# The place of the stores in the sync engine's queue, in a quantized feed-forward layer on eight cores

## The edit

In the loop over the jobs, the stores of the output weights, of the gate and of h are issued at the head of an iteration, ahead of the weight load, the value and output weight loads and the load of a stored gate. The stores keep the semaphores that they wait for and that they raise; their own order has changed too, output weights now ahead of gate and h.

```diff
         for j in range(NJ):
+            for n in OW_AT[j - 1] if j else ():
+                if n > NH and n % 2 == 1:
+                    store_oq(oq_due)
+                    oq_due += 1
+            if 1 <= j <= NA:
+                store_sg(j - 1)
+            if j >= NA and JOBS[j - 1][0] == V_:
+                store_h(v_due)
+                v_due += 1
             if j + 7 < NJ:
                 load_w(j + 7)
             for q in VAL_AT[j + 1] if j + 1 < NJ else ():
                 load_vs(q)
             if j == OWS - 2:
                 e.wait_ge(a_vabs, NH)
             for n in OW_AT[j + 1]:
                 load_os(n)
-            if 1 <= j <= NA:
-                store_sg(j - 1)
-            if j >= NA and JOBS[j - 1][0] == V_:
-                store_h(v_due)
-                v_due += 1
             if j >= NA and JOBS[j][0] == G_ and JOBS[j][1] < 2 * NA:
                 load_sg(JOBS[j][1] - NA)
-            for n in OW_AT[j - 1] if j else ():
-                if n > NH and n % 2 == 1:
-                    store_oq(oq_due)
-                    oq_due += 1
```

## The computation

```python
def bit_linear(x, w, b):
    scale_x = 127.0 / clip(max(abs(x), axis=-1), 1e-05)
    x_dq = clip(round(x * scale_x), -128, 127) / scale_x
    gamma_w = clip(mean(abs(w)), 1e-05)
    w_dq = clip(round(w / gamma_w), -1, 1) * gamma_w
    return x_dq @ w_dq.T + b
x = layernorm(u + mixer(u))                   # 2048 features
gate = silu(bit_linear(x, gate_w, gate_b))    # 8192 hidden
val = bit_linear(x, val_w, val_b)
out = layernorm(x + bit_linear(gate * val, out_w, out_b))
```

## Baseline

| | |
|---|---|
| time, median of 3 runs | 3300.76 us (3295.41 to 3311.42) |
| the profiled execution | 3306.29 us, span of its slowest core 3304.8 us |
| spans of the 8 cores | 3276.6 to 3304.8 us |
| TensorE busy | 3001.7 us (91%) |
| VectorE, ScalarE busy | 1260.8 us (38%), 1115.2 us (34%) |
| transfers | 746.94 MB, mean 226 GB/s |
| chain of waits that ended last | TensorE 61%, DMA 24% (sg_scr<-sg 7%, os<-ow 6%, sg<-sg_scr 4%, wst<-gw 4%) |
| VectorE's evictions waiting for gate stores | 371.6 us, 23 times |
| output weight clips waiting for their stores | 133.3 us, 14 times |

### Profiler output for the unedited kernel

How to read it: one execution, slowest core, us unless ns; L and a number is a source line. 1 busy time by engine, 2 the same in 40 slices (tenths; PEclk the granted TensorE clock), 3 DMA queues, 4 the chain that set the end, 5 groups by cost and what they waited for, 6 DMA issues and landing times.

```text
span 3304.8 us, 32894 instructions; the slowest of 8 cores (3276.6 to 3304.8 us)
## 1 busy us (share of the span) xinstructions
PE 3001.7 (91%) x13352; PEld 1398.6 (42%) x13516; DVE 1260.8 (38%) x977; ACT 1115.2 (34%) x867; POOL 73.8 (2%) x20
## 2 busy tenths in 40 slices
PE   7889687778799999999998989999689999999997
PEld 4555333333344444444443444444334444444443
DVE  3444311121244444444444545545460712604301
ACT  3666544444344444444433434345100010100101
POOL 0000000000000000000000000000111011020100
PEclk7787798898899999999999999999789999999998
DMA  7999566666577777777789999999663744736621
GB/s 220 320 321 313 200 245 244 250 231 249 184 246 253 254 241 255 254 241 255 236 213 245 240 249 240 256 238 228 224 228 122 247 166 164 269 128 214 219 77 64
DMA packets 142661, 746.94 MB, mean 226 GB/s; under 512 B 12336, under 2 KB 29040, under 8 KB 61936
## 3 DMA queue, kind: packets, MB, share of 16 engines
q1 hardware_dynamic: 142512, 744.85, 70.2%
HBM read 598.00 MB, written 146.80 MB: 225 GB/s over the span
## 4 chain that ended last, share of the span: by engine, by line
PE 61%; DMA 24%; DVE 5%; issue 4%; ACT 3%; SPq 2%; DVEq 1%; ACTq 0%
PE pA L592 16%; PE pB L592 15%; PE pB L626 13%; PE pA L626 13%; DMA sg_scr<-sg 7%; DMA os<-ow 6%; DMA sg<-sg_scr 4%; DMA wst<-gw 4%; PE pA L529 1%; PE pA L525 1%; DVE wq L766 1%; DMA oq_scr<-oqb 1%; SPq L363 1%; ACT junk L933 1%; DVE oqb L775 1%
## 5 line engine op out<-in xcount | busy, mean ns | idle before, releaser
L592 PE MATMUL pA<-X,wq 128*128 128x512 bf16 x4015 | 915.7, 387 | 83.9 <-DVE sg L817 51.4
L592 PE MATMUL pB<-X,wq 128*128 128x512 bf16 x4013 | 907.0, 384 | 57.4 <-DVE sg L817 35.9
L592 PEld LDWEIGHTS pA<-X,wq 128*128 128x128 bf16 x4096 | 405.8, 99 | 586.0 <-issue 122.6
L592 PEld LDWEIGHTS pB<-X,wq 128*128 128x128 bf16 x4096 | 403.6, 99 | 553.0 <-issue 83.8
L626 PE MATMUL pA<-owb,hq 128*128 128x512 fp8e4 x2048 | 448.4, 382 | 27.5 <-DVE hq L870 27.5
L626 PE MATMUL pB<-owb,hq 128*128 128x512 fp8e4 x2048 | 443.3, 379 | 0.0
L1025 ACT ACTIVATE junk<-zb,cols 128x2048 bf16<-128x2048 f32 x16 | 31.8, 1990 | 902.1 <-DVE cols L896 902.1
L626 PEld LDWEIGHTS pA<-owb,hq 128*128 128x128 bf16 x2048 | 201.3, 98 | 273.4 <-issue 35.0
L626 PEld LDWEIGHTS pB<-owb,hq 128*128 128x128 bf16 x2048 | 200.3, 98 | 241.7
L977 ACT ACTIVATE os<-os,cols 128x2048 int32<-128x2048 f32 x64 | 128.1, 2002 | 405.3 <-DMA os<-ow 405.1
L960 ACT ACTIVATE wst<-wst,cols 128x2048 int32<-128x2048 f32 x128 | 254.1, 1987 | 17.8 <-DVEq L747 17.8
(11 more groups left out here) (99 smaller groups left out, 1296.1 us busy)
## 6 DMA issues: line engine op xcount, KB each, us to landing
os<-ow SPq DMA_DIRECT2D x128, 1024.0 KB, 9.7
wst<-gw SPq DMA_DIRECT2D x124, 1024.0 KB, 10.6
wst<-vw SPq DMA_DIRECT2D x64, 1024.0 KB, 7.3
h_scr<-hb SPq DMA_DIRECT2D x64, 1024.0 KB, 13.8
hs<-h_scr SPq DMA_DIRECT2D x64, 1024.0 KB, 8.3
owb<-oq_scr SPq DMA_DIRECT2D x64, 1024.0 KB, 4.9
os<-vw SPq DMA_DIRECT2D x32, 1024.0 KB, 10.3
hb<-vw SPq DMA_DIRECT2D x32, 1024.0 KB, 10.6
```

Source lines behind the costliest of these rows:

```text
L592: mm = e.matmul(ps[:, n * 512:(n + 1) * 512], wq[j % NWQ][:, k, :], X[:, k, n * 512:(n + 1) * 512], start=(k == 0), stop=(k == NK - 1))
```

## On the chip

Run time went down by 4.1%.

The changed kernel took 3173.76 us in the median, and its ratio to the kernel before is 0.9587 (95% interval 0.9508 to 0.9665), so it is 4.1% faster, about 136 us. The profiled execution took 3150.51 us, the shortest of them, with a span of 3149.0 us on its slowest core.

What follows compares the result with a forecast made beforehand. The prediction took the gate store to bound the first 28 jobs, with transfers as a second floor. From 3301 us it took 100 us there and 8 us in later jobs, giving 3193 us, range 3160 to 3240.

Steps and rivals of the forecast that it cites:

- The bound: First 28 jobs, all gate tiles: the gate store bounds the kernel; one job takes about 20 us, its landing included.
- The mechanism: Gate jobs: each store, issued as soon as its SiLU is done, leaves about one job earlier, hiding its landing behind a job.
- The first term: Gate stretch from 410 to 857 us: transfer time leaves 104 us to gain, counted as 100 us.
- The floor: Gate stretch, 410 to 857 us: its 109 MB take 343 us at 318 GB/s, instead of 447 us.
- its own floor: TensorE, 410 to 857 us: 1424 matmul records take 317 us at the undisturbed rate, so at most 130 us to gain.
- The second term: Later jobs, 1600 to 2250 us: 53 us lost, but DMA is busy at 0.92, so only 8 us counted.
- The way to slower: In-order sync queue: stores waiting for late SiLUs delay loads, 1 us in some 20 jobs, about 3321 us; slower had chance 0.02.
- The sum: Whole kernel: 3301 us less 100 us for the gate stretch and 8 us for later jobs gives 3193 us.

## Review

### Why the prediction was right in its sum and wrong in parts

**The main cause.** The kernel was faster because the gate store, which stood last in each burst of transfers, no longer empties the queue. Before, the next burst was held by a chain of four steps: the store lands, the eviction into its buffer runs, the clip behind it runs, and only that clip releases the next weight load. From 585.7 to 589.2 us the transfers moved 0 GB/s, and so (once 2 GB/s) behind each of the 22 gate evictions from 410 to 850 us; over the 447 us from 410 to 857 us they reached 244 GB/s and the DMA engines were busy for a share of 0.67. After, it was 328 GB/s at a share of 1.00. These gaps of 3.5 us are 77 us; the rest of the gain of the gate stage was not told apart, but the transfers were slow on both sides of the gap too (208 GB/s in the 5.7 us ahead of it, 117 in the 2.1 us behind). With the gate stores moved alone the kernel took 3201.4 us, ratio 0.9661 (0.9638 to 0.9685), 112 of the 136 us. The Trainium skill's page "DMA: Bandwidth & Descriptors", section "Anatomy of one DMA — SWDGE (gpsimd) path", says that the DMA engines do not wait on semaphores and that such a wait happens on the issuing sequencer. The section is about transfers that GpSimd issues; the zero rate in these windows, of transfers that the sync engine issues, agrees: the sync engine waited for a clip, and the loads were not yet issued.

**The bound, right.** The prediction took the gate store as the bound of the first 28 jobs, from a store issued at 570.27 us that ended an eviction's wait at 585.72 us. The landings of gate stores make up 54% of the chain that ended last from 410 to 857 us, and 47.3 and 34.8 of TensorE's 51.4 and 35.9 us of waits for gate evictions lie in this stage. With only the stores of h moved VectorE's waits for gate stores stayed at 372.0 us, with only those of the output weights at 376.3 us (371.6 before), and with only the gate stores moved they fell to 139.7 us.

**The mechanism, wrong in one step.** The prediction said that each store is issued about one job earlier, and that this hides the landing behind a job. The stores did leave earlier, but the landing is not hidden: VectorE still waited 139.1 us for gate stores in the changed kernel, and the median landing went only from 14.0 to 12.0 us. Nor is the earlier issue needed. With the gate stores moved ahead of the loads but still made to wait for the same clip as the weight load, so that they left no job earlier, the kernel took 3205.1 us, ratio 0.9675 (0.965 to 0.9701): 108 of the 112 us. What counted is what stands behind the store in the queue. VectorE still waited 188.2 us for gate stores there; with loads in flight behind them, such waits hardly reached TensorE, whose waits for gate evictions were 13.2 and 9.1 us in this kernel, 7.1 and 0.9 us in the changed one. No run separates the filled gap from the shorter wait that came with it; that the gap is the cost is read from the zero rates.

**The first term, 100 us, about right.** The profiles show 110 us up to the point where the scale of the value weights is known (847.8 to 738.3 us, median of the cores), the timed kernel with the gate stores alone moved 112 us. The prediction took this term from a floor and not from its mechanism: the 109 MB of the stretch at the 318 GB/s of the first stage. So the wrong step did not touch the number, and that much is luck. The floor holds: the stage then ran at 328 GB/s, at which 109 MB take 332 us, 115 us less than 447, and from 485 to 742 us the chain that ended last runs mostly through loads of value weights. TensorE is near its own floor too, busy for 309.4 of the 320 us from 410 to 730 us.

**The second term, 8 us, too small.** The prediction gave the later jobs 8 us, because the DMA share was 0.92 there and moving stores moves no bytes. These jobs, where output weights and h are stored, became 42 us shorter in the profiles (1516.3 to 1474.3 us). By the timed runs the output weight stores alone are worth 25 us (ratio 0.9923, 0.9899 to 0.9947) and the stores of h alone 11 us (0.9966, 0.995 to 0.9982). The step that failed was to read a DMA share of 0.92 as a stretch with nothing left. At the same share of 0.92 the changed kernel moved 254 GB/s for 239 (252 to 258 for 239 to 244 over the eight cores). The profile before had the loss in sight: the clips of output weights waited 133.3 us for their stores, and VectorE does such a clip ahead of the eviction that TensorE needs; those waits are gone. The chain that ended last had it too. In this stretch of the kernel before it runs, on all eight cores, through stores of h (1.3 to 8.3% of it), stores of output weights (1.2 to 2.4%) and loads of stored gates (1.3 to 8.1%); three pieces on the slowest core (start us, us, what):

```profile
1724.23 24.03 DMA h_scr<-hb
...
1770.72 19.86 DMA oq_scr<-oqb
...
1825.26 24.69 DMA sg<-sg_scr
```

In the changed kernel it holds none of these stores on any core, and loads of stored gates for at most 4.7%. So the share alone did not say how much could still be moved; why the rate rose at the same share no run here shows.

**The way to slower, present and harmless.** The prediction feared that a store held up by a late SiLU would delay the loads behind it. The sync queue's waits (us in total, times, longest) come first for the kernel before, from 410 to 857 us, then for the changed kernel, from 410 to 730 us. L332 is a weight load waiting for a clip, L367 a gate store waiting for its SiLU, L362 a value load waiting for a value sum:

```profile
SPq L332 <- DVE wq L766: 370.1, 22, 18.4
...
SPq L367 <- ACT sg L1005: 139.2, 22, 9.8
SPq L332 <- DVE wq L766: 78.9, 22, 7.0
SPq L362 <- ACT junk L993: 52.8, 22, 4.1
```

The queue does wait 139.2 us for SiLUs, but its wait for clips fell from 370.1 to 78.9 us. The sum of the three is 271 us, 0.85 of the stretch, where 370.1 us were 0.83: the waiting only moved from one semaphore to others. It did no harm, since the transfers already issued kept the DMA engines busy meanwhile (a share of 1.00).

**The sum.** 3193 us were predicted and 3173.76 us measured; as gains, 108 us were predicted and about 136 us measured by the ratio. Of the 28 us between these, the gate stage makes about 12 (112 for 100) and the later jobs about 16 (24 for 8). The third stage did not move (852.8 and 852.2 us). The parts timed alone, 112, 25 and 11 us, add up to 148 us, the whole to about 136 us; the intervals allow for the difference, and whether the parts overlap was not settled.

### What to carry to other kernels

In a queue that is worked in order, look at what is in flight when the transfer that everybody waits for lands. If it is the last one issued and the next issue depends on its landing, the transfers stop once in each turn; here that showed as a share of 0.67 with VectorE waiting for a store. Put the transfer that releases a buffer ahead of the prefetches of the same turn; here it did not have to leave earlier, it only had to have loads behind it. Do not take a high DMA share for a full pipe without the GB/s beside it.

### What the runs showed of the hardware

For 10 us of a gate job of the kernel before, from 570.3 to 580 us, a core moved 405 to 408 GB/s at a share of 0.99 to 1.01, while over the gate stage of the changed kernel, at a share of 1.00, it moved 328 GB/s. So one and the same share stood for two rates. The Trainium skill's page "HBM Reference", section "Specifications (TRN2)", gives about 358 GB/s as a core's share when both cores of a pair stream, and says that a core streaming alone measures well above that. The sustained 328 GB/s lies under that share, and the burst above it. What the next core did during the burst is not settled: core 1 moved 295 GB/s in the first half of it and 3 GB/s in the second, but each core's times count from its own start, and no row says how far apart the starts are.
